# Rotary halves in alternate partitions, traded by two transfers, and a first attention pipelined over three tiles

### Which function is being tuned?

```python
q = einsum('bsd,ed->bse', x, Wq) + bq        # k, v likewise
qk = einsum('bsd,btd->bst', q, k)
theta = 0.5 + 0.2 * sigmoid(qk) + 0.15 * tanh(qk) + 0.1 * relu(qk)
attn = softmax(theta, axis=-1)
out = einsum('bst,btd->bsd', attn, v)
return einsum('bsd,ed->bse', out, Wo) + bo
...
def rotate_half(x):                          # in the local layers, per head of 64
    x1, x2 = jnp.split(x, 2, -1)
    return jnp.concatenate([-x2, x1], -1)
q = q * cos * scale + rotate_half(q) * sin * scale
k = k * cos * inv + rotate_half(k) * sin * inv
```

### What does the change do?

In the first attention the loop over sequences is unrolled into 32 steps. Most buffers are doubled and taken by the step's parity. At step s, scores are computed for tile s+1, tanhs and the relu term for tile s, the maximum and the shift for tile s-1, and exponential, transposes and weighted sum for tile s-2; the normalization and the projections of the next sequence are placed between these. The output projection is multiplied into the value projection's weights at the start (`w_out`), so the weighted sum gives the projected output. Row maxima are taken of the relu and half tanh terms alone (the shift's factor is -0.1 in place of -0.15), before the second tanh term is added. All of the transposed probabilities are copied by ScalarE.

In the local layers the two halves of each head stand in alternate partitions (weights, scales and tables are laid out so on the host), and a trade is 2 transfers of every second partition in place of 4 of 32 adjoining ones.

```diff
+        NS = SEQ // P
+        STEPS = BATCH * NS
+        two = lambda s, sh: [sb(f"{s}{i}", sh) for i in range(2)]
+        w, bias = sb("w", [P, 4, P]), sb("bias", [P, 4])
+        w_out, out_bias, gated_bias = sb("w_out", [P, P]), sb("out_bias", [P, 1]), sb("gated_bias", [P, BATCH])
+        xc, sq, xn = sb("xc", [P, SEQ]), sb("sq", [P, SEQ]), sb("xn", [P, SEQ])
+        var, rstd, tmp = sb("var", [P, 2 * 4]), sb("rstd", [P, 2 * 4]), sb("tmp", [P, 2 * 4])
+        h, q, k, v = two("h", [P, SEQ]), two("q", [P, SEQ]), two("k", [P, SEQ]), two("v", [P, SEQ])
+        t1, t2, theta, probs = two("t1_", [P, SEQ]), two("t2_", [P, SEQ]), two("theta", [P, SEQ]), two("probs", [P, SEQ])
+        probsT = two("probsT", [P, SEQ])
+        mx, shift, total, recip = two("mx", [P, 1]), two("shift", [P, 1]), two("total", [P, 1]), two("recip", [P, 1])
+        spread, upd = sb("spread", [P, P]), sb("upd", [P, P])
...
+            def scores(s):
+                if s < STEPS:
+                    b, j = divmod(s, NS)
+                    pe.wait_ge(qk_ready, START + 4 * b + 4)
+                    if s >= 2:
+                        pe.wait_ge(scores_used, START + s - 1)
+                    for c in range(2):
+                        ins = nc.tensor.matmul(ps_s[s % 2][:, half(c)], q[b % 2][:, j * P:(j + 1) * P], k[b % 2][:, half(c)], start=True, stop=True)
+                    ins.then_inc(scores_ps, 1)
+
+            def across(s):
+                if 0 <= s < STEPS:
+                    pe.wait_ge(probs_ready, START + s + 1)
+                    if s:
+                        pe.wait_ge(probsT_ready, START + s)
+                    for i in range(NS):
+                        ins = nc.tensor.transpose(ps_t[:, i * P:(i + 1) * P], probs[s % 2][:, i * P:(i + 1) * P], ident[:, :])
+                    ins.then_inc(probsT_ps, 1)
+
+            def weighted(s):
+                if 0 <= s < STEPS:
+                    b, j = divmod(s, NS)
+                    pe.wait_ge(recip_ready, START + s + 1)
+                    if s:
+                        pe.wait_ge(upd_ready, START + s)
+                    nc.tensor.transpose(ps_o[:, P:2 * P], recip[s % 2][:, 0:1].broadcast_to([P, P]), ident[:, :]).then_inc(recip_ps, 1)
+                    pe.wait_ge(probsT_ready, START + s + 1)
+                    pe.wait_ge(v_ready, START + 2 * b + 2)
+                    for i in range(NS):
+                        ins = nc.tensor.matmul(ps_o[:, 0:P], v[b % 2][:, i * P:(i + 1) * P], probsT[s % 2][:, i * P:(i + 1) * P], start=i == 0, stop=i == NS - 1)
+                    ins.then_inc(pv_ps, 1)
+
...
+            for s in range(STEPS + 2):
+                b, j = divmod(s, NS)
+                across(s - 2)
+                if j == 0:
+                    values(b, 1)
+                if j == 1:
+                    mean(b + 1, 1)
+                if j == 4:
+                    spread_rstd(b + 1, 0)
+                if j == 6:
+                    project(b + 1, 1)
+                if j == 7:
+                    project(b + 1, 3)
+                    weighted(s - 2)
+                    scores(s + 1)
+                    values(b + 1, 0)
+                else:
+                    scores(s + 1)
+                    weighted(s - 2)
+                if j == 0:
+                    mean(b + 1, 0)
+                if j == 2:
+                    variances(b + 1)
+                if j == 4:
+                    spread_rstd(b + 1, 1)
+                if j == 5:
+                    project(b + 1, 0)
+                if j == 6:
+                    project(b + 1, 2)
 
         @block.scalar
         def _(act):
+
+            def squares(b, c):
+                if b < BATCH:
+                    act.wait_ge(xc_ready, START + 2 * b + c + 1)
+                    nc.scalar.activation(sq[:, half(c)], xc[:, half(c)], ACT.Square).then_inc(sq_ready, 1)
+
...
+            def tanhs(s):
+                if s < STEPS:
+                    act.wait_ge(scores_ps, START + s + 1)
+                    nc.scalar.activation(t1[s % 2][:, :], ps_s[s % 2][:, :], ACT.Tanh, scale=0.5)
+                    nc.scalar.activation(t2[s % 2][:, :], ps_s[s % 2][:, :], ACT.Tanh).then_inc(tanhs_ready, 1)
+
+            def exponentials(s):
+                if 0 <= s < STEPS:
+                    act.wait_ge(theta_ready, START + s + 1)
+                    nc.scalar.activation(probs[s % 2][:, :], theta[s % 2][:, :], ACT.Exp, bias=shift[s % 2][:, :], scale=0.15,
+                                         accum_out=total[s % 2][:, :]).then_inc(probs_ready, 1)
+
+            def across_out(s):
+                if 0 <= s < STEPS:
+                    act.wait_ge(probsT_ps, START + s + 1)
+                    if s >= 2:
+                        act.wait_ge(pv_ps, START + s - 1)
+                    nc.scalar.activation(probsT[s % 2][:, :], ps_t[:, :], ACT.Copy).then_inc(probsT_ready, 1)
+
...
+            for s in range(STEPS + 2):
+                b, j = divmod(s, NS)
+                exponentials(s - 2)
+                if j == 0:
+                    values_out(b, 0)
+                if j == 5:
+                    h_out(b + 1, 0)
+                if j == 6:
+                    qk_out(b + 1, 0)
+                if j == 7:
+                    qk_out(b + 1, 2)
...
+            gates = const["mod"][:, 2 * BATCH:3 * BATCH]
+            nc.vector.tensor_scalar(gated_bias[:, :], gates, out_bias[:, 0:1], None, ALU.mult)
+            nc.vector.tensor_copy(w_out[:, :], ps_ln[:, 0:P]).then_inc(setup_done, 1)
...
+            def relu_terms(s):
+                if s < STEPS:
+                    i = s % 2
+                    dve.wait_ge(tanhs_ready, START + s + 1)
+                    if s >= 2:
+                        dve.wait_ge(probs_ready, START + s - 1)
+                    nc.vector.scalar_tensor_tensor(theta[i][:, :], ps_s[i][:, :], 0.0, t1[i][:, :], ALU.max, ALU.add).then_inc(scores_used, 1)
+
+            def row_maxima(s):
+                if 0 <= s < STEPS:
+                    dve.wait_ge(scores_used, START + s + 1)
+                    nc.vector.tensor_reduce(mx[s % 2][:, :], theta[s % 2][:, :], AX.X, ALU.max).then_inc(mx_ready, 1)
+
+            def shifts(s):
+
+                if 0 <= s < STEPS:
+                    dve.wait_ge(mx_ready, START + s + 1)
+                    nc.vector.tensor_scalar(shift[s % 2][:, :], mx[s % 2][:, :], -0.1, None, ALU.mult)
+
+            def tanh_terms(s):
+                if 0 <= s < STEPS:
+                    i = s % 2
+                    nc.vector.scalar_tensor_tensor(theta[i][:, :], theta[i][:, :], 2.0 / 3.0, t2[i][:, :], ALU.mult, ALU.add).then_inc(theta_ready, 1)
+
+            def reciprocals(s):
+                if 0 <= s < STEPS:
+                    dve.wait_ge(probs_ready, START + s + 1)
+                    if s >= 2:
+                        dve.wait_ge(recip_ps, START + s - 1)
+                    nc.vector.reciprocal(recip[s % 2][:, :], total[s % 2][:, :]).then_inc(recip_ready, 1)
+
+            def spread_out(s):
+                if s >= 0:
+                    dve.wait_ge(pv_ps, START + s + 1)
+                    nc.vector.tensor_copy(spread[:, :], ps_o[:, P:2 * P]).then_inc(spread_ready, 1)
+
+            def scaled(s):
+                if s >= 0:
+                    dve.wait_ge(spread_ready, START + s + 1)
+                    nc.vector.scalar_tensor_tensor(upd[:, :], ps_o[:, 0:P], modcol(const, 0, 2, s // NS), spread[:, :], ALU.mult, ALU.mult).then_inc(upd_ready, 1)
+
+            def added(s):
+                if s >= 0:
+                    dve.wait_ge(upd_ready, START + s + 1)
+                    cols = slice(s * P, (s + 1) * P)
+                    nc.vector.scalar_tensor_tensor(x[:, cols], upd[:, :], gated_bias[:, s // NS:s // NS + 1], x[:, cols], ALU.add, ALU.add).then_inc(x_done, 1)
+
...
+            for s in range(STEPS + 3):
+                b, j = divmod(s, NS)
+                if j == 1:
+                    centre(b + 1, 0)
+                row_maxima(s - 1)
+                spread_out(s - 3)
+                shifts(s - 1)
+                scaled(s - 3)
+                reciprocals(s - 2)
+                tanh_terms(s - 1)
+                added(s - 3)
+                if j == 5:
+                    normed(b + 1, 1)
+                relu_terms(s)
+                if j == 1:
+                    centre(b + 1, 1)
+                if j == 3:
+                    rstds(b + 1)
+                if j == 4:
+                    normed(b + 1, 0)
+
 
 def local_layers(nc, const, t):
...
-        SWAP, VMOVE = 16 * 4, 16 * 6
+        SWAP, VMOVE = 16 * 2, 16 * 6
...
-                for a in range(4):
-                    here, there = (slice(HALF * k, HALF * k + HALF) for k in (a, a ^ 1))
-                    sp.dma_start(swapped[there, :], msin[here, :]).then_inc(swap_ready[i], 16)
+                for half in range(2):
+                    sp.dma_start(swapped[1 - half:P:2, :], msin[half:P:2, :]).then_inc(swap_ready[i], 16)
...
```

(165 more changed lines are left out.)

54 lines of the change are left out of this document (1 added, 53 removed).

### Where does the old version spend its time?

One profiled execution on the slowest core, in us unless ns is written; L12 is line 12 of the kernel. 1 busy time (PEld: TensorE's weight loads), 2 busy tenths in 40 slices (PEclk: granted clock), 3 DMA queues, 4 the chain that ended last, 5 costly groups with the idle time before them and its releaser, 6 DMA issues. The chain is left out here.

```text
span 5236.6 us, 176300 instructions
## 1 busy us (share of the span) xinstructions
PE 4141.3 (79%) x68250; PEld 2934.0 (56%) x68250; DVE 3477.7 (66%) x6841; ACT 3135.9 (60%) x8480; POOL 1083.3 (21%) x856
## 2 busy tenths in 40 slices
PE   5665588888888888888888888888888888885368
PEld 4443466666666666665666566666666666653134
DVE  4444577767777677666777676767776777764655
ACT  2332366766666666666666676767666767662123
POOL 0000222222222222222222222222222222220012
PEclk8776799999999999999999999999999999996579
DMA  0001233333333333333333333333333333320000
GB/s 25 0 0 39 58 78 74 74 76 85 86 74 73 75 81 88 78 75 75 81 84 78 75 75 74 89 80 74 74 75 87 84 74 76 76 67 11 0 9 12
DMA packets 138442, 336.61 MB, mean 64 GB/s; under 512 B 44880, under 2 KB 46032, under 8 KB 137552
## 3 DMA queue, kind: packets, MB, share of 16 engines
q1 hardware_dynamic: 137808, 326.67, 26.5%
HBM read 22.41 MB, written 2.10 MB: 5 GB/s over the span
## 5 line engine op out<-in xcount | busy, mean ns | idle before, releaser
L990 ACT ACTIVATE loc_probs<-loc_pair,loc_ebias,loc_rnorm 128x64 f32<-128x64 f32 x3072 | 1199.5, 430 | 14.1 <-DVE loc_ebias L1150 11.7
L691 POOL TENSOR_TENSOR loc_ks<-loc_mcos,loc_swapped 128x1024 f32<-128x1024 f32 x192 | 453.3, 2361 | 1854.7 <-DVE loc_kr L1138 1363.1
L738 PE MATMUL loc_pair<-loc_hs,loc_wqk 128*128 128x256 f32 x3072 | 763.4, 392 | 40.5 <-issue 36.3
L990 ACT ACTIVATION_READ_ACCUMULATOR loc_probs<-loc_pair,loc_ebias,loc_rnorm 128x1 f32 x3072 | 710.2, 231 | 0.0
L691 POOL TENSOR_TENSOR loc_qr<-loc_mcos,loc_swapped 128x1024 f32<-128x1024 f32 x192 | 452.9, 2359 | 1210.1 <-DMA loc_swapped<-loc_msin 1210.1
L738 PEld LDWEIGHTS loc_pair<-loc_hs,loc_wqk 128*128 128x128 f32 x3072 | 572.7, 194 | 149.8 <-issue 55.0
L1090 DVE SCALAR_TENSOR_TENSOR loc_mcos<-loc_pair,loc_scal,loc_tab 128x1024 f32<-128x1024 f32 x384 | 490.9, 1278 | 197.0 <-ACT loc_sq L972 178.6
L1148 DVE TENSOR_REDUCE loc_mx<-loc_pair 128x8 f32<-128x512 f32 x384 | 264.4, 688 | 480.4 <-PE loc_pair L782 472.4
L972 ACT ACTIVATE loc_sq<-loc_pair 128x1024 f32<-128x1024 f32 x384 | 395.8, 1031 | 276.1 <-PE loc_pair L738 276.0
L1099 DVE SCALAR_TENSOR_TENSOR loc_msin<-loc_pair,loc_scal,loc_tab 128x1024 f32<-128x1024 f32 x384 | 489.9, 1276 | 33.7 <-DMA loc_swapped<-loc_msin 33.4
L782 PE MATMUL loc_pair<-loc_kr,loc_qr 64*32 64x64 f32 x24576 | 321.9, 227 | 151.8 <-issue 151.7
(11 more groups left out here) (244 smaller groups left out, 7419.5 us busy)
## 6 DMA issues: line engine op xcount, KB each, us to landing
loc_swapped<-loc_msin SPq DMA_DIRECT2D x1536, 128.0 KB, 2.3
loc_veven<-loc_vodd SPq DMA_DIRECT2D x768, 64.0 KB, 2.0
loc_veven<-loc_vodd SPq DMA_DIRECT2D x384, 128.0 KB, 2.3
loc_wqk<-wqk_dram SPq DMA_DIRECT2D x12, 512.0 KB, 3.7
loc_wv<-wv_dram SPq DMA_DIRECT2D x6, 512.0 KB, 3.3
loc_wo<-wo_dram SPq DMA_DIRECT2D x6, 512.0 KB, 4.4
x<-xT_dram SPq DMA_DIRECT2D x1, 2048.0 KB, 7.5
loc_tab<-tables_dram SPq DMA_DIRECT2D x1, 2048.0 KB, 7.7
```

The lines of the kernel that those rows point to most:

```text
L691: nc.gpsimd.tensor_tensor(dst, mcos[i % 2][:, :], swapped[:, :], ALU.add).then_inc(rope_add, 1)
L738: ins = nc.tensor.matmul(pairs[b][:, p // 2, (p % 2) * UNIT:(p % 2 + 1) * UNIT], wqk[:, k, w:w + P], hs[u.odd][:, :], start=True, stop=True)
L990: ins = nc.scalar.activation(probs[x][:, p, hp, :], pairs[b][:, hp, p * 2 * WIN:(p + 1) * 2 * WIN], ACT.Exp, bias=ebias[x][:, k:k + 1], sc ...
```

### How long did it take before?

| what | value |
| --- | --- |
| median of 3 runs | 5213.91 us (5198.06 to 5218.83) |
| the profiled execution's own time | 5238.39 us |
| its span | 5236.6 us |
| TensorE matmul busy | 4141.3 us, 79% |
| VectorE busy | 3477.7 us, 66% |
| ScalarE busy | 3135.9 us, 60% |
| GpSimd busy | 1083.3 us, 21% |
| first and last score matmul of the first attention start at | 55.4 us and 431.2 us |
| first and last trade of rotary halves are issued at | 553.0 us and 4686.0 us |

### Did it help?

The edit saved 3.1% of the run time.

The changed kernel takes 5047.27 us, the median of 4 runs (5032.48 to 5061.24), beside 5214.32 us before (4 runs, 5198.06 to 5218.83): ratio 0.9686, 95% interval 0.9662 to 0.971, 167 us less.

What follows compares the result with a forecast made beforehand. The prediction took a chain through one set of buffers to bound the first attention, with TensorE setting the pace after. From 5214 us, 165 for the attention and 25 for the trade left 5024 us, range 4950 to 5090.

Steps and rivals of the forecast that it cites:

- The attention was forecast at 165 us less: First attention: overlapping tiles and the next sequence's normalization saves 4 x 52 = 208 us, less about 43, net about 165 us.
- a chain through one set of buffers: First attention before: exponential waits 3.68 us for the shift, weighted sum 2.31 us for the transposed copy; no engine full.
- A sequence was put at 54 us: First attention: TensorE's work at nearly full clock plus handover losses takes 54 us a sequence instead of 106.
- VectorE's estimate of 48 us: First attention: VectorE's 54.06 us a sequence loses one half-tile copy per tile and falls to about 48.
- 43 us "given back": First attention: fill, drain, the first sequence's normalization that cannot overlap and some lower-clock time return about 43 of 208 us.
- The trade was forecast at 25 us less: Local stage: two transfers per trade instead of four save 0.25 us for each of 96 units, about 25 us.
- the forecast had 0.5: Local stage: the last half of a trade lands perhaps 0.5 us sooner.
- The way to a loss: Local stage: every-second-partition rows move slower, trades land 3 us later, costing 576 us, about 5600 us total; slower: 0.04.
- The sum: Whole kernel: 5214 - 165 - 25 = 5024 us; faster by over 0.5%: 0.94.

### Why the total was right and one of its two terms was wrong

**Main cause of the measured outcome.** The first attention, taken alone, brings the kernel to 4990.53 us against 5185.46 on the same chip, ratio 0.962 (0.958 to 0.9659): about 195 us. Its score matmuls span 178.5 us in place of 375.8. The new trade of rotary halves takes about 34 us of that back, because GpSimd's additions now run into chains of small VectorE operations: with it the whole change ends at 0.9686.

**The attention was forecast at 165 us less and gave about 195.** The mechanism was named rightly: no engine was full, a chain through one set of buffers was the bound, and with tiles overlapped TensorE would set the pace at a high clock. It is busy 58.1 of 60 us at a granted clock of 1.00 now (68.02 of 106 at 0.77 before). The size was off in one term. A sequence was put at 54 us: 48 of TensorE's work and some for handovers. 8 tiles at 5.76 us are 46, of which TensorE is busy about 45 (116.19 of 120 us), so the handovers cost almost nothing. VectorE's estimate of 48 us was off too (97.90 of 120 us, about 38 a sequence), without effect, since TensorE sets the pace. The other term, 43 us "given back" for fill, drain and the first sequence's normalization, held: the sum counts 106 us for each of the four sequences, while the part ahead of the first scores stays as it was (the first score matmul starts at 55.4 us before and 55.2 after). With 46 in place of 54 the forecast's own sum is 4 x 60 - 43 = 197 us, and the score matmuls' span fell by 197.3.

Two parts of it were undone one at a time. With only two tiles in flight the score matmuls span 56.1 us more, with the next sequence's normalization and projections in one block between two sequences 51.4 us more. That leaves about 90 of the 197 us to neither alone. The forecast had laid the weight on the chain inside the steps; hiding the boundary is worth about as much. The rest may lie in what both runs kept (the folded output projection, part of TensorE's higher clock, 0.97 with two tiles and 0.84 with the block between sequences against 0.77, doubled buffers, a normalization done in wide pieces, no draining of the tiles between sequences), or in the two acting together, as they were never undone at once. How it divides was not measured.

**The trade was forecast at 25 us less and cost about 34 us beside the new attention.** The trade is the exchange of rotary halves by two transfers in place of four. This step failed in its sign. The forecast said "GpSimd, which waits for the trades, has slack" and counted only what a sooner landing gives, not what runs beside the addition that it starts. The landing did come sooner, by about 1.0 us a trade (the forecast had 0.5). But GpSimd's addition of 1024 columns, 2.35 us long, begins when the trade lands, and while it runs, the next of VectorE's small operations on two operands in SBUF stands until it ends: one Newton step (of a chain of small operations that computes the inverse square roots of the norms) of 0.23 us took 2.31 us and ended together with the addition. Before, in the unit read, the additions began 0.29 and 0.46 us after the chains' ends. The six Newton groups together took 276 us more of VectorE's time over 96 units than before (637.8 against 361.4), and TensorE's wait for the end of the layer norm's chain grew from 8.4 to 65.7 us. With the trade alone in the kernel before, the time rose to 1.0157 (1.0116 to 1.0197) of it. With two waits that hold the second and fourth addition of a unit until the chains have ended, that same kernel fell to 0.992 (0.9893 to 0.9946), and the whole change from 0.9686 to 0.9558 (0.952 to 0.9596), with TensorE's wait at 2.3 us in both. So the price was the meeting of the two engines, not the transfers, and it was on the path.

The Trainium skill, page "SBUF — State Buffer", section "Who interferes with whom", states this: a VectorE instruction with two SBUF inputs contends with a GpSimd instruction that reads SBUF, and "Issue order, not op shape, decides who blocks". By that rule the smallest operation pays the whole of the longest one, and the trace agrees (2.27 us for a step of 128x2 numbers, behind an addition of 2.35 us). With it, the distances of 0.29 and 0.46 us in the timeline of before read as a warning: a trade that lands 1.0 us sooner puts the addition inside the chain.

**The way to a loss** was forecast as slower transfers that land a trade 3 us late. The opposite happened: the trades landed sooner, and that did the harm.

**The sum** of 5024 us lay 23 us under the measured 5047. That it came so near is luck: 30 us too little for the attention stood against about 60 too much for the trade (25 forecast as gain, 34 measured as loss beside the new attention). The two leave 29 us, against 23; the figures come from separate comparisons and don't close to the microsecond.

**Left open:** the trade alone costs more in the kernel before (1.57%) than beside the new attention (0.66% by the ratios). The local stage's code is the same in both; its trades span 4190.2 us in one (some 20 of them because the slowest of its four executions was profiled) and 4120 to 4137 in three others. TensorE's wait for the chain differs too (93.8 and 65.7 us), so the engines may meet more or less often, but what sets that was not found. The two waits were not tried apart. In TensorE's idle time only the layer norm's chain shows (4.3 us with the new attention alone, 65.7 with the trade added); its wait for the spread head norms (`rk_wide`) is 8.8 and 5.1 us in the same two. And one meeting stays: the small operation `ebias` takes 976 ns in the mean with the additions held too, where it takes 170 alone; what that costs was not measured.

### What carries over to other kernels?

An engine with slack is not free to move: ask what else runs when its work starts sooner. Where GpSimd and VectorE both read pairs of operands from SBUF, place long GpSimd operations behind VectorE's chains of small ones, by a wait if need be; here two such waits took the kernel from 0.9686 to 0.9558. And in a loop of short sequences with a drain between them, look for the boundary first: hiding it was worth about as much here as another tile in flight (51.4 and 56.1 us, each undone alone).

### What did the runs show of the hardware that was not expected?

The queue's transfers took less time for the same bytes. Rows of the page's part on DMA queues before and after (packets, MB, share of 16 engines' span):

```profile
q1 hardware_dynamic: 137808, 326.67, 26.5%
```

```profile
q1 hardware_dynamic: 125520, 326.63, 20.1%
```

26.5% of 5236.6 us is 1388 us and 20.1% of 5041.9 us is 1013 us of the 16 engines. It follows the trade, not the attention: 27.8% with the new attention alone, 19.1% with the trade alone. The packets are 12288 fewer, 16 for each of the 768 transfers saved, which moves few bytes. A transfer of 256 KB from every second partition landed in 2.6 us, one of 128 KB from 32 adjoining partitions in 2.3 us. The Trainium skill, page "SBUF — State Buffer", section "Door 1: The DMA port swizzle (why `[64,N]` ≈ `[32,N]`)", states that 32 adjoining partitions reach 8 of 16 ports and that the rate goes by the ports reached; by that page's table every second partition of all 128 reaches all 16. The numbers here fit it, but no run set the number of transfers apart from the choice of partitions.

A small operation can be lengthened tenfold with no row that names the cause: the profile books the stall as busy time of VectorE (2.31 us for 0.23), not as a wait. VectorE's busy time is 3716.5 us, against 3416.7 with the new attention alone, and that meant loss. A mean that changes for an instruction that the diff doesn't touch is the sign to look for.
